# An attention and mixture-of-experts block: fillers from final counts, values also times minus lambda, expert tables in three pieces

**Trace summary.** The page is one execution under the profiler, slowest core; times in us unless marked ns, Lnnn a source line. Parts: engine busy times, 40 slices in busy tenths (PEclk is TensorE's granted clock), DMA queues, the critical chain, the costliest instruction groups (busy, mean ns, idle before and its releaser), DMA issues. The chain is left out here.

```text
span 1419.5 us, 41284 instructions
## 1 busy us (share of the span) xinstructions
PE 1317.1 (93%) x13806; PEld 1067.1 (75%) x13807; DVE 1106.8 (78%) x2847; ACT 974.3 (69%) x2042; POOL 848.5 (60%) x1254
## 2 busy tenths in 40 slices
PE   2899999999999999999999999997698999999984
PEld 1577777777777777777777777775688999999973
DVE  5878788888888888888888888887577666666647
ACT  2477777787787877878778787776574555556540
POOL 3255677677676776767767677665374344344346
PEclk9999999999999999999999999999899999999995
DMA  5445445454454644444444444331922121121119
GB/s 139 119 108 142 124 130 141 125 148 132 129 144 124 152 109 118 121 112 126 109 116 119 117 121 111 102 88 39 147 56 55 51 54 51 50 55 52 52 42 340
DMA packets 168969, 155.14 MB, mean 109 GB/s; under 512 B 20387, under 2 KB 146217, under 8 KB 168788
## 3 DMA queue, kind: packets, MB, share of 16 engines
q1 hardware_dynamic: 148168, 124.53, 34.0%
q0 software_dynamic: 8640, 16.93, 3.9%
q10 hardware_dynamic: 11984, 11.42, 2.9%
HBM read 87.64 MB, written 66.07 MB: 108 GB/s over the span
## 5 line engine op out<-in xcount | busy, mean ns | idle before, releaser
L1186 ACT ACTIVATE probs<-p_exp 128x512 f32<-128x512 f32 x768 | 448.0, 603 | 134.4 <-PE p_exp L1006 117.5
L1640 POOL TENSOR_SCALAR_AFFINE_SELECT probs<-probs 128x256 f32<-128x256 f32 (+1 forms) x768 | 366.8, 486 | 278.1 <-ACT probs L1186 264.8
L1395 DVE TENSOR_REDUCE mx<-p_max 128x2 f32<-128x512 f32 x512 | 351.0, 687 | 135.9 <-PE p_max L980 134.8
L807 POOL DMA_INDIRECT pair_out<-probs,v x142 | 142.3, 1002 | 204.4 <-ACT probs L632 176.4
L1029 PE MATMUL p_out<-probs,v 128*32 128x256 f32 (+1 forms) x4096 | 220.2, 332 | 11.0 <-POOL probs L1640 3.1
L978 PE MATMUL p_max<-kt,qt 96*128 96x256 bf16 x1024 | 197.7, 274 | 22.4 <-DVE probs L1373 11.3
L1006 PE MATMUL p_exp<-qt,kt 100*128 100x256 bf16 x1024 | 195.3, 272 | 0.0
L1029 PEld LDWEIGHTS p_out<-probs,v 128*32 128x32 f32 x4096 | 112.3, 109 | 81.6 <-POOL probs L1640 20.4
L1398 DVE TENSOR_REDUCE mx<-p_max 128x4 f32<-128x512 f32 x256 | 172.7, 675 | 0.6 <-PE p_max L989 0.5
L1650 POOL DMA_INDIRECT rows_sorted<-h,idx x128 | 134.9, 1054 | 35.8 <-issue 19.3
L621 ACT ACTIVATE ot<-p_exp 128x512 f32<-128x512 f32 x142 | 84.9, 598 | 93.1 <-PE p_exp L535 88.9
(11 more groups left out here) (190 smaller groups left out, 2783.8 us busy)
## 6 DMA issues: line engine op xcount, KB each, us to landing
qt<-q_parts SPq DMA_DIRECT2D x64, 384.0 KB
q_parts<-part_h SPq DMA_DIRECT2D x96, 128.0 KB, 2.0
kt<-k_parts SPq DMA_DIRECT2D x128, 96.0 KB
v<-rows_sorted SPq DMA_DIRECT2D x71, 130.0 KB, 2.2
q_parts<-part_m SPq DMA_DIRECT2D x64, 128.0 KB, 2.0
kt<-k_parts SPq DMA_DIRECT2D x128, 64.0 KB
kt<-pair_out SPq DMA_DIRECT2D x16, 512.0 KB, 8.5
mods<-mod_rows SPq DMA_DIRECT2D x32, 192.0 KB
```

What stands on the lines that cost most here:

```text
L807: nc.gpsimd.indirect_dma_start(pair_out, bass.IndirectOffsetOnAxis(rows_in[j.slot][:, t, DIM:DIM + 1].bitcast(U32), 0), rows_out[:, j.slot ...
L1186: nc.scalar.activation(probs[:, g % 2, k, :], p_exp[:, k, :], ACT.Exp, scale=SCALE).then_inc(exp_done.sem, 1)
L1395: m = V.reduce_max(mx[:, w, 1, :, h8:h8 + 1].rearrange("p t o -> p (t o)"), p_max[:, bank, :].rearrange("p (t k) -> p t k", t=2), AX.X, ne ...
L1640: G.affine_select(out=blocks, in_=blocks, compare_op=ALU.is_ge, fill=zero, base=0, pattern=[[0, 2 if k < 2 else 4], [1, P]], channel_multi ...
```

**Old kernel.**

| what | before |
|---|---|
| median of three runs | 1422.78 us (1418.82 to 1422.97) |
| the profiled execution: time, span | 1421.28 us, 1419.5 us |
| TensorE busy over the span | 1317.1 us (93%) |
| VectorE, ScalarE, GpSimd busy | 1106.8, 974.3, 848.5 us |
| TensorE busy in 400 to 700 us (steady attention) | 295.11 of 300 us, granted clock 1.00 |
| TensorE busy in 960 to 990, 990 to 1020, 1020 to 1060 us (the drain) | 21.21 of 30, 18.77 of 30, 36.10 of 40 us |
| granted clock in the same three stretches | 0.94, 0.89, 0.91 |
| TensorE busy in 1060 to 1350 us (expert tiles) | 284.70 of 290 us, granted clock 0.99 |

**Computes.**

```python
h = layernorm(x) * (1 + ca) + sa
A1, A2 = causal softmax of Q1 K1 / sqrt(8), of Q2 K2 / sqrt(8)      # per head
lam = exp(sum(lq1 * lk1)) - exp(sum(lq2 * lk2)) + 0.8                # one number per head
O = (A1 - lam * A2) @ V;  O = O / rms(O) * rms_scale * 0.2
x = x + ga * (O @ W_o.T)
h = layernorm(x) * (1 + cb) + sb
y = sum over the 2 best experts e of gate_e * (silu(h @ gate_w[e].T) * (h @ up_w[e].T)) @ down_w[e].T
out = x + gb * y
```

**Change tried.** It has three parts. The fillers are now written after the counts of all 32 batches, two blocks of 128 rows for each expert instead of eight, on the sync queue behind the loads of tiles 9 to 11; the scatters no longer wait for them. In `v` each head has 34 columns (values, a one, values times minus lambda, a one) instead of 32 (values, a one, zeros); GpSimd makes the second half once for each batch, a matmul takes a window of 32 columns beginning at column 0 or 17, and ScalarE's copy of the outputs is one plain copy of two blocks. The setup operations that spread lambda over the partitions go. The last tables are made in three pieces: the first where the whole was, the second behind part 0 of tile 8, the third behind part 2 of tile 8; the running sums over experts become a product with a comparison made with the early tables, and a reduction.

```diff
+VS = 2 * (2 * DH + 1)
-LATE = 3
-AHEAD = (LATE * SEQ + FT) // P
+AHEAD = FT // P
-        v = sb("v", [P, 2, NT, NH, VW])
+        v = sb("v", [P, 2, NT * NH * VS + 16])
+        v_heads = v[:, :, 0:NT * NH * VS].rearrange("p a (n k) -> p a n k", k=VS)
...
         def ffn_sp(sp):
             for c in range(3 * RING // 2, EARLY):
                 load_rows(sp, Tile(None, c))
+            sp.wait_ge(tables, 1)
+            for e in range(NE):
+                start = sp.value_load(endi[0:1, e:e + 1], min_val=0, max_val=NE * REGION - AHEAD * P)
+                sp.dma_start(rows_sorted[bass.ds(start, AHEAD * P), :].rearrange("(m p) r -> p m r", p=P),
+                             fill[:].unsqueeze(1).to_broadcast([P, AHEAD, RW])).then_inc(filled, 16)
             sp.wait_ge(tables, TABLE_STEPS)
             sp.wait_ge(filled, 16 * FILLS)
...
-                if i.c == NB:
-                    sp.wait_ge(tables, 1)
-                    for e in range(NE):
...  the same value_load and dma_start, AHEAD blocks each
-                            if bR.c == NB - LATE - 1:
+                            if bR.c == NB - 1:
                                 V.tensor_copy(endi[:], carry[:]).then_inc(tables, 1)
...
-                    if b.c == NB - LATE:
-                        pool.wait_ge(filled, 16 * FILLS)
...
+            # with the early tables:
+            step(V.tensor_tensor(early_ge[:, 0:NE, :], tileno[:, 0:NE].unsqueeze(2).to_broadcast([P, NE, NE]),
+                                 tileno[:, 0:NE].unsqueeze(1).to_broadcast([P, NE, NE]), ALU.is_ge))
...
+        def first_tiles(dve):            # beginning of make_tables, up to jump
-            for e in range(1, NE):
-                step(V.tensor_tensor(first[:, e:e + 1], first[:, e:e + 1], first[:, e - 1:e], ALU.add))
+            step(V.tensor_tensor(early_ge[:, 0:NE, :], early_ge[:, 0:NE, :],
+                                 first[:].unsqueeze(1).to_broadcast([P, NE, NE]), ALU.mult))
+            step(V.reduce_sum(first[:], early_ge[:, 0:NE, :], AX.X))
+
+        def experts_of_tiles(dve):       # the comparison, its sum, tile_exp
+        def rows_of_tiles(dve):          # the product with jump, its sum, tile_row
...
             def body(j):
                 for part in range(3):
                     tile_dve(dve, j, part)
+                    if j.static and j.c == IN_DRAIN and part == 0:
+                        experts_of_tiles(dve)
+                    if j.static and j.c == IN_DRAIN and part == 2:
+                        rows_of_tiles(dve)
...
                 if g == 0:
                     wait(pe, v_ready, b)
+                    wait(pe, v_signed, b)
+                        at = (tile * NH + 2 * g + j // 2) * VS + j % 2 * (2 * DH + 1)
                         m = nc.tensor.matmul(p_out[32 * j:32 * j + 32, g % 2, SEQ - n:SEQ],
-                                             v[:, b.par, tile, 2 * g + j // 2, :], src,
+                                             v[:, b.par, at:at + VW], src,
...
-                for k in range(2):
-                    g = 2 * q + k
-                    m = nc.scalar.activation(ot[:, q // 2, 2 * (q % 2) + k, :], p_out[:, k, :], ACT.Copy,
-                                             scale=out_scale[:, g:g + 1])
-                m.then_inc(ot_ready.sem, 1)
+                nc.scalar.copy(ot[:, q // 2, 2 * (q % 2):2 * (q % 2) + 2, :], p_out[:]).then_inc(ot_ready.sem, 1)
...
-                spread = probs[:, 1, 0:2, :].rearrange("p a k -> p (a k)")
-                step(V.memset(spread, 1.0))
-                step(V.tensor_copy(spread.rearrange("p (g j t d) -> p (g j) t d", j=2, t=2, d=VW)[:, :, 1, 0:2 * DH],
-                                   neg_lam[:].unsqueeze(2).to_broadcast([P, NH, 2 * DH])))
-                by_row = spread.rearrange("p (g k) -> p g k", g=PAIRS)
-                step(V.tensor_tensor(by_row, by_row, idf[:].unsqueeze(1).to_broadcast([P, PAIRS, P]), ALU.mult))
-                step(V.reduce_sum(out_scale[:], by_row, AX.X))
...
+                    if s == 10 and active(bV):           # on GpSimd
+                        if bV.c == 0:
+                            pool.wait_ge(setup_v, SETUP_SCALE)
+                        wait(pool, v_ready, bV)
+                        heads = v_heads[:, bV.par].rearrange("p (t h) k -> p t h k", t=NT)
+                        G.tensor_tensor(heads[:, :, :, 2 * DH + 1:4 * DH + 1], heads[:, :, :, 0:2 * DH],
+                                        neg_lam[:].unsqueeze(1).unsqueeze(3).to_broadcast([P, NT, NH, 2 * DH]),
+                                        ALU.mult).then_inc(v_signed.sem, 1)
```

More of the change, by code:

```diff
@@ L60 @@
 NBANKS = 3 * PAIRS
-SETUP_SILU, SETUP_SCALES, SETUP_LAM, SETUP_MASKS, SETUP_SCALE, SETUP_DONE = 3, 4, 6, 7, 13, 23
+SETUP_SILU, SETUP_SCALES, SETUP_LAM, SETUP_MASKS, SETUP_SCALE, SETUP_DONE = 3, 4, 6, 7, 9, 19
 ROWS_OUT = 2
@@ L160, in adaln_block @@
         neg_lam = sb("neg_lam", [P, NH])
-        out_scale = sb("out_scale", [P, PAIRS])
         ct = sb("ct", [P, NB])
@@ L282, in adaln_block @@
         v_ready = ev("v_ready")
+        v_signed = ev("v_signed")
         max_ps = ev("max_ps", NBANKS)
@@ L400, in adaln_block @@
         kt_view = kt[:].rearrange("p a t h k -> p (a t h k)").bitcast(F32)
-        v_rows = (v[:].rearrange("p a t h k -> p a (t h k)")[:, :, 0:RING // 2 * 2 * RW]
+        v_heads = v[:, :, 0:NT * NH * VS].rearrange("p a (n k) -> p a n k", k=VS)
+        v_rows = (v[:, :, 0:RING // 2 * 2 * RW]
                   .rearrange("p a (r t k) -> p a r t k", r=RING // 2, t=2))
@@ L474, in groups @@
                     body(Tile(reg, c, FIN_RING))
-        EARLY_STEPS = 21
-        TABLE_STEPS = 19
+        EARLY_STEPS = 22
+        TABLE_STEPS = 14
         def load_rows(sp, j):
@@ L694, in make_early_tables, with table_step @@
             step(V.tensor_scalar(base_row[:], tileno[:], float(FT), first_used[:], ALU.mult, ALU.add))
+            step(V.tensor_tensor(early_ge[:, 0:NE, :], tileno[:, 0:NE].unsqueeze(2).to_broadcast([P, NE, NE]),
+                                 tileno[:, 0:NE].unsqueeze(1).to_broadcast([P, NE, NE]), ALU.is_ge))
             assert count[0] == EARLY_STEPS, count
-        def make_tables(dve):
+        table_count = [1]
+        def table_step(dve, ins):
+            table_count[0] += 1
+            ins.then_inc(tables, 1)
+            dve.wait_ge(tables, table_count[0])
+        left = FFN_TILES - EARLY
+        ge = table_view[:, 0:left * NE].rearrange("p (j e) -> p j e", e=NE)
+        sums = table_view[:, left * NE:left * (NE + 1)]
+        def first_tiles(dve):
             V = nc.vector
-            count = [1]
             def step(ins):
-                count[0] += 1
-                ins.then_inc(tables, 1)
-                dve.wait_ge(tables, count[0])
+                table_step(dve, ins)
             dve.wait_ge(route.sem, ROUTE_STEPS * NB)
@@ L715, in make_tables, with step @@
             step(V.tensor_scalar(jump[:], jump[:], float(FT), float(REGION), ALU.mult, ALU.add))
-            for e in range(1, NE):
-                step(V.tensor_tensor(first[:, e:e + 1], first[:, e:e + 1], first[:, e - 1:e], ALU.add))
-            left = FFN_TILES - EARLY
-            ge = table_view[:, 0:left * NE].rearrange("p (j e) -> p j e", e=NE)
-            sums = table_view[:, left * NE:left * (NE + 1)]
+            step(V.tensor_tensor(early_ge[:, 0:NE, :], early_ge[:, 0:NE, :],
+                                 first[:].unsqueeze(1).to_broadcast([P, NE, NE]), ALU.mult))
+            step(V.reduce_sum(first[:], early_ge[:, 0:NE, :], AX.X))
+        def experts_of_tiles(dve):
+            V = nc.vector
+            def step(ins):
+                table_step(dve, ins)
             wait(dve, exp_ps, LAST)
@@ L726, in make_tables, with step @@
             V.tensor_scalar(tile_exp[:, EARLY:FFN_TILES], sums, float(FF), float((NE - 1) * FF), ALU.mult, ALU.min)
+        def rows_of_tiles(dve):
+            V = nc.vector
+            def step(ins):
+                table_step(dve, ins)
             step(V.tensor_tensor(ge, ge, jump[:].unsqueeze(1).to_broadcast([P, left, NE]), ALU.mult))
@@ L729, in make_tables @@
             step(V.tensor_tensor(tile_row[:, EARLY:FFN_TILES], base_row[:, 0:left], sums, ALU.add))
-            assert count[0] == TABLE_STEPS, count
+            assert table_count[0] == TABLE_STEPS, table_count
         def bring_low(dve, j):
@@ L864, in body @@
             def body(i):
-                if i.c == NB:
-                    sp.wait_ge(tables, 1)
-                    for e in range(NE):
-                        start = sp.value_load(endi[0:1, e:e + 1], min_val=0, max_val=NE * REGION - AHEAD * P)
-                        sp.dma_start(rows_sorted[bass.ds(start, AHEAD * P), :].rearrange("(m p) r -> p m r", p=P),
-                                     fill[:].unsqueeze(1).to_broadcast([P, AHEAD, RW])).then_inc(filled, 16)
                 b = i.plus(4)
@@ L1205, in body @@
```

(10 more changed lines are left out.)

**Forecast.** TensorE was taken to set the end nearly everywhere, through its waits and clock. Gains of 7 + 2 + 4 + 2.5 less 1 gave 14.5, rounded up to 15.5 us: 1407 us against 1422.78, range 1400 to 1414 us.

**Effect.** Faster: a run takes 1.3% less time than it did.

The changed kernel took 1404.40 us (four runs, 1403.43 to 1404.94) against 1422.88 us for the kernel before (four runs, 1418.82 to 1424.86): 18.5 us less, ratio 0.9872 (95% interval 0.9853 to 0.9891). In a later comparison the same two kernels took 1404.45 and 1418.16 us, ratio 0.9888 (0.9868 to 0.9907), or 13.7 us. The changed kernel stood still between the two; the kernel before was 4.7 us faster in the second, and the experiments explain that only in part.

A forecast was written before the change was run, and what follows sets the result against it.

The forecast's parts named there:

- The wait for rows behind the fillers: In the drain, row loads queue behind filler writes on the sync queue; about 7 of TensorE's 8.2 us wait would go.
- About 2 us more from the clock behind that wait: After the drain's row wait, a 16-matmul group takes 3.35 instead of 1.95 us and neighbours stretch; about 2 us gained.
- The tables, 4 us with the clock: At the last tables, TensorE's 4.1 us wait for VectorE shrinks; 4 us gained with the clock, after about 1 us given back.
- The start, 2.5 us: At the start, four VectorE operations leave; of TensorE's 3.01 us wait for the first maxima, 2.5 us is gained.
- 1 us for GpSimd's multiplication: GpSimd gets one multiplication per batch, 1.28 us by its nearest row; TensorE seldom waits for it, so 1 us lost in all.
- The path to a slower kernel: GpSimd's multiplication delays the masks in every batch; fully exposed 41 us, hence about 1448 us; chance of slower 0.03.
- 1 us for smaller waits on copies in the drain: In the drain, smaller waits on copies go; the sum of 14.5 us was rounded up to 15.5 us for them.

**Why the prediction was right, and which terms were off.**

The main cause of the gain is that the row loads of the drain no longer stand behind filler writes on the sync queue. With the old fillers put back alone the kernel took 1410.03 us instead of 1404.45 us, and TensorE again waited for rows (4.2 us). With the old fillers kept at full volume, but issued behind those loads, the wait was gone and the kernel before fell from 1418.12 to 1414.05 us. Next come the tables (4.3 us when they alone were again made in one piece) and the start (2.8 us when minus lambda alone was again applied in ScalarE's copies, with the setup operations that this needs). Every run of these three is slower than every run of the changed kernel; by their scatter, which of fillers and tables weighs more is not certain.

The forecast was 1407 us, 15.5 us less; measured were 18.5 us less in the first comparison and 13.7 us in the second. Point by point:

- *The wait for rows behind the fillers, about 7 of its 8.2 us.* The mechanism was right: eight writes of 520 KB held the sync queue for 15.90 us, and the rows came behind them. The first of these loads was issued 2.9 us after the down projection of tile 0 began, in the changed kernel 7.1 us before it. The size was read from one execution as if it were fixed. Three traces with those fillers in front of the loads show 4.2, 5.9 and 8.2 us, with the fillers landing in 7.6, 8.3 and 10.2 us by the median. Put back alone, they cost 5.6 us. How much of the scatter of the kernel before (1414.7 to 1424.9 us over all comparisons) comes from this is not shown: in the second comparison its 23 runs lie within 3.3 us, and the four of the changed kernel within 5.0 us. Three row loads issued behind the fillers took 7.2 to 9.0 us to land, and the same loads of the changed kernel, with no filler before them, 2.3 to 2.8 us. The Trainium skill's page "DMA: Bandwidth & Descriptors", section "Queues, rings and completion order", says that each DMA engine consumes the descriptors of a ring in order. The row loads fit that. But order on the queue is not all that slowed them: two stores that GpSimd issued on its own queue in the same microseconds took 6.8 and 7.0 us, and 2.3 us once the fillers had landed.
- *About 2 us more from the clock behind that wait.* This step missed in the traces of the first comparison. A stretch at the lower clock right behind the wait did go: from the down projection of tile 0 to that of tile 3, TensorE was busy 20.1 us before and 19.1 us after. But the changed kernel ran slower ahead of it (granted clock 0.87 instead of 0.94 up to the down projection of tile 0, busy 43.7 instead of 41.7 us), so over the whole drain it was busy 84.3 us against 83.3 us for the same work. This sum varies: it was 85.2 us in a second trace of the kernel before, and 87.6 us with the old fillers put back alone. So against these three traces the clock's share lies between 1.0 us lost and 3.3 us gained, where the forecast had one value; why the low stretches fall where they do stays open.
- *The tables, 4 us with the clock.* Right. The traces part by 3.9 us there, 2.7 us of it idle time and 1.2 us a higher clock, and the old tables put back alone brought the 4.1 us wait and 4.3 us. The two long pieces, 1.5 us each on VectorE, cost at most 0.9 us between the parts of tile 8: the down projections of tiles 8 and 9 stand 5.75 us apart, later neighbours 4.85 us. What remains are waits of TensorE for VectorE of up to 1.4 us. The late fillers and tables were not late for tile 12: no wait for rows is left.
- *The start, 2.5 us.* Right, and sized low. The four operations that left VectorE (three over 1,024 columns, one over 256) had taken 3.8 us. The 3.01 us wait went entirely and the first values projection came 3.8 us earlier, of which 0.5 us was there before the first score matmul. With minus lambda alone put back to ScalarE's copies the kernel was 2.8 us slower at the end.
- *1 us for GpSimd's multiplication.* It took 1.06 us for each batch rather than 1.28, and cost nothing in the steady loop: a batch takes 29.65 us with it and 29.65 to 29.67 us without. GpSimd has idle time waiting for ScalarE's exponentials in which the multiplication fits (227 us before its masks over the span of the changed kernel). The path to a slower kernel, 41 us if fully exposed, did not come about in any part.
- *1 us for smaller waits on copies in the drain.* Did not show in the end. ScalarE's scaled copies kept TensorE waiting 2.4 us there before and not after, but the waits for GpSimd's masks rose from 2.6 to 4.0 us in the same steps. That leaves 1.0 us, and yet the stretch that holds these steps, from the last values projection to the down projection of tile 0, took 53.59 us in the changed kernel and 53.18 us with the scaled copies put back alone.

That the total was met is in part luck. The wait with its clock, 9 us of the forecast, was worth 5.6 us when the fillers were put back alone; the start was worth a little more and GpSimd's multiplication cost nothing; and the kernel before itself moved by 4.7 us from one comparison to the other, so that the forecast of 15.5 us lies between the two measured gains.

**What to carry to other kernels.**

A bulk write that nobody waits for soon still delayed the small loads issued behind it on the same queue here; issue the loads first, even when the volume can't be cut. Size a wait that ends with DMA traffic from more than one execution, since how fast the traffic lands varies. Compare busy time and clock between landmarks that both kernels have, and not over the same microseconds, once one kernel is ahead of the other. A dependent chain of small operations in front of a stage change can be cut into pieces and put between the parts of the next tile, as long as its result is needed only some tiles later.

**What the runs showed of the hardware.**

The issue of filler writes from the sync queue does not scale with their size: eight of 520 KB took 13.5 to 15.9 us in four traces, eight of 130 KB took 8.9 to 9.2 us in four others. From one issue to the next it was 1.2 us even where the issuing instruction itself took 0.37 us; among the large ones, that instruction stretched to as much as 2.5 us. Three row loads of 130 KB took 2.73 us, also 1.2 us from one to the next.

On ScalarE one plain copy of 128x512 out of PSUM took 579 ns, the two scaled copies of the kernel before, half of it each, 473 ns each. A plain copy of 128x256 out of PSUM took 388 ns in the trace of the changed kernel. By an estimate from these three, of the 367 ns that the one copy saves, about 170 ns are the scaling's and about 200 ns come from one instruction instead of two.

Short stretches at the lower clock are not tied to the same instructions from one kernel to the next: at the start, the changed kernel had one from 42.9 us on (a values projection of 1.92 us instead of 1.03) that neither trace of the kernel before had at that place. Its lead fell from 3.8 to 2.5 us by the second batch, and by the fifth it was 3.7 us ahead again; where it made this up was not traced.
